# Transposes of the attention probabilities and of V on TensorE instead of the DMA queue

**Profiler page.** How to read it: one execution, slowest core, us unless ns; L and a number is a source line. 1 busy time by engine, 2 the same in 40 slices (tenths; PEclk the granted TensorE clock), 3 DMA queues, 4 the chain that set the end, 5 groups by cost and what they waited for, 6 DMA issues and landing times.

```text
span 8844.5 us, 62364 instructions; the slowest of 8 cores (8820.2 to 8844.5 us)
## 1 busy us (share of the span) xinstructions
PE 5020.2 (57%) x21760; PEld 2252.9 (25%) x21760; DVE 1653.7 (19%) x3339; ACT 1239.3 (14%) x2572; POOL 175.5 (2%) x231
## 2 busy tenths in 40 slices
PE   4465456466574655747566474664747554446555
PEld 1122222232232322313223232332313222212222
DVE  2202201112121121212212121121211211210210
ACT  1102101111111111111111111111111111101110
POOL 0000000000000000000000000000000000000000
PEclk9677777687786877868778687887868777778767
DMA  4221223111120211212111110111211002322122
GB/s 74 48 31 38 45 31 53 19 29 23 24 31 18 30 20 28 30 18 30 20 28 27 23 30 18 29 23 26 30 20 28 15 14 85 78 53 31 38 45 41
DMA packets 490403, 293.19 MB, mean 33 GB/s; under 512 B 340816, under 2 KB 474224, under 8 KB 487792
## 3 DMA queue, kind: packets, MB, share of 16 engines
q0 software_dynamic: 154192, 155.24, 12.3%
q1 hardware_dynamic: 335904, 133.97, 6.6%
HBM read 339.49 MB, written 25.17 MB: 41 GB/s over the span
## 4 chain that ended last, share of the span: by engine, by line
PE 55%; DMA 21%; DVE 11%; ACT 6%; issue 6%; DVEq 1%; ACTq 0%; SPq 0%; POOLq 0%
PE psF L648 22%; PE psF L722 15%; DMA PTs<-Pst 9%; PE psF L415 8%; ACT Pst L753 5%; PE psF L379 5%; DVE stat L740 4%; DMA f2b<-f 3%; DMA f2a<-f 3%; PE psF L797 3%; DVE Pst L774 1%; DMA Vtm<-Vfm 1%; DMA f1a<-f 1%; DMA f1b<-f 1%; DVE psF L734 1%
## 5 line engine op out<-in xcount | busy, mean ns | idle before, releaser
L648 PE MATMUL psF<-ln_fm,wsl 128*128 128x512 bf16 x8704 | 1907.2, 382 | 42.7 <-DMA wsl<-wkqv 42.7
L797 PE MATMUL psF<-PTs,Vtm 128*64 128x128 bf16 x2176 | 277.8, 310 | 2456.0 <-DMA PTs<-Pst 2456.0
L722 PE MATMUL psF<-Kb,Qb 128*128 128x512 bf16 (+3 forms) x5120 | 1356.6, 437 | 17.1 <-DVE Vfm L683 17.1
L648 PEld LDWEIGHTS psF<-ln_fm,wsl 128*128 128x128 bf16 x8704 | 861.1, 99 | 1083.9 <-issue 84.1
L797 PEld LDWEIGHTS psF<-PTs,Vtm 128*64 128x64 bf16 x2176 | 224.6, 168 | 2566.5 <-issue 2566.5
L722 PEld LDWEIGHTS psF<-Kb,Qb 128*128 128x128 bf16 x5120 | 567.8, 119 | 736.3 <-issue 471.2
L753 ACT ACTIVATE Pst<-psF,stat 128x512 bf16<-128x512 f32 (+3 forms) x640 | 399.0, 623 | 2092.0 <-DVE stat L744 2056.2
L671 ACT ACTIVATE Qb<-psF,bkqvq_sb 128x512 bf16<-128x512 f32 x512 | 351.9, 687 | 1387.4 <-PE psF L648 1387.3
L734 DVE TENSOR_TENSOR psF<-psF,mneg 128x128 f32<-128x128 f32 x256 | 76.6, 299 | 2510.1 <-PE psF L722 2510.1
L415 PE MATMUL psF<-mha,f2a 128*128 128x512 bf16 x1024 | 348.5, 517 | 327.5 <-DMA f2a<-f 319.6
L415 PE MATMUL psF<-mhb,f2b 128*128 128x512 bf16 x1024 | 345.0, 513 | 329.0 <-DMA f2b<-f 321.1
(11 more groups left out here) (101 smaller groups left out, 2043.5 us busy)
## 6 DMA issues: line engine op xcount, KB each, us to landing
wsl<-wkqv POOLq DMA_DIRECT2D x64, 1024.0 KB, 10.7
f2a<-f POOLq DMA_DIRECT2D x64, 512.0 KB, 5.3
f2b<-f POOLq DMA_DIRECT2D x64, 512.0 KB, 5.4
f1a<-f POOLq DMA_DIRECT2D x8, 1024.0 KB, 10.1
xta<-x SPq DMA_DIRECT2D x4, 2048.0 KB, 8.0
xs<-xta SPq DMA_DIRECT2D x4, 2048.0 KB, 7.4
x1t<-xs SPq DMA_DIRECT2D x4, 2048.0 KB, 8.9
xs<-x1t SPq DMA_DIRECT2D x4, 2048.0 KB, 7.8
```

Of the source, the lines that this page charges most:

```text
L648: outap=outap, ts=ts: e.matmul(outap, wsl[g][:, gw * c + 128 * jj: gw * c + 128 * jj + ofw], ln2_fm[:, 2048 * c + 512 * ts: 2048 * c + 512 ...
L722: lambda e, c=c, i=i, kw=kw, st=st, qb=qb: e.matmul(bank(st[i], kw), Qb[:, 2048 * c + 128 * qb: 2048 * c + 128 * (qb + 1)], Kb[:, 2048 * c ...
L797: lambda e, i2=i2, ob=ob, ntile=ntile: e.matmul(psF[0:64, 512 * ob: 512 * ob + 128], Vtm[:, 128 * i2: 128 * i2 + 64], PTs[:, 128 * i2: 128 ...
```

**Starting point.**

| What | Value |
|---|---|
| time, median of 3 runs | 9019.99 us (8851.02 to 9047.66) |
| time of the profiled execution | 8846.24 us |
| its span, slowest core | 8844.5 us |
| TensorE busy | 5020.2 us, 57% |
| VectorE busy | 1653.7 us, 19% |
| ScalarE busy | 1239.3 us, 14% |
| DMA queue of the transposes | 6.6% of 16 engines |
| attention stage, 1470 to 7250 us | TensorE busy 3384.59 us of 5780 |
| one block with 12 key tiles | DVE normalises from 3914.51 for 0.63 us; the transpose runs from 3915.31 for 3.64 us; the product with V starts at 3919.19 us |

**Computes.**

```python
y = jnp.einsum('bnd,hde->bhne', x, Wkqv) + bkqv[None, :, None, :]
k = y[..., :Dm]
q = y[..., Dm:2 * Dm]
v = y[..., 2 * Dm:]
A = jnp.einsum('bhnd,bhmd->bhnm', q, k) / jnp.sqrt(jnp.float32(Dm))
A = jnp.where(mask[None, None], A, -jnp.inf)      # causal
A = jax.nn.softmax(A, axis=-1)
sa = jnp.einsum('bhnm,bhmd->bnhd', A, v).reshape(Bm, Nm, Dm)
return sa @ Wp + bp
```

**Change tried.** Both DMA transposes are replaced by TensorE transposes against the identity, four tiles of 128 x 128 to a group, into the two halves of the PSUM tile `psT`; one VectorE copy empties each group. The helper `psT_group` that does this was in the kernel already and serves the FFN and the projection. A block needs (number of key tiles + 3) // 4 groups, and V needs 4 groups per head. `PTs` gets a second buffer, `Vtm` shrinks to 64 columns per tile, and the memset of the unused rows of `Vfm` is gone. The exponentiation of block qb now waits for the TensorE transposes of block qb - 2 instead of the DMA.

```diff
-                sch.emit("sync", lambda e: e.dma_start_transpose(
-                    Vtm[:].rearrange("p (i q) -> p i q", i=16),
-                    Vfm[:].rearrange("p (i k) -> p i k", i=16)),
-                    waits=[("sV", vfm_done), ("sT", av_done.get((h - 1, 15), 0)),
-                           ("sIO", sch.cnt["sIO"])],
-                    inc="sIO", inc_amt=16)
+                for vg in range(4):
+                    tiles = [
+                        (lambda e, col, i2=4 * vg + q: e.transpose(
+                            psT[:, col: col + 128],
+                            Vfm[:, 128 * i2: 128 * (i2 + 1)], ident[:]))
+                        for q in range(4)]
+                    psT_group(tiles,
+                              lambda e, col, vg=vg: e.tensor_copy(
+                                  Vtm[:, 256 * vg: 256 * (vg + 1)].rearrange(
+                                      "p (s v) -> p s v", s=4),
+                                  psT[:, col: col + 512].rearrange(
+                                      "p (s v) -> p s v", s=4)[:, :, 0:64]),
+                              waits_extra=[("sV", vfm_done),
+                                           ("sT", av_done.get((h - 1, 15), 0))])
...
-                    sch.emit("sync", lambda e, par=par, ntile=ntile: e.dma_start_transpose(
-                        PTs[:, 0: 128 * ntile].rearrange("p (i q) -> p i q", i=ntile),
-                        Pst[par][:, 0: 128 * ntile].rearrange("p (i k) -> p i k", i=ntile)),
-                        waits=[("sV", nrm),
-                               ("sT", av_done.get((h, qb - 1),
-                                      av_done.get((h - 1, 15), 0))),
-                               ("sIO", sch.cnt["sIO"])],
-                        inc="sIO", inc_amt=16)
+                    PTs = PTs2[par]
+                    for tg in range((ntile + 3) // 4):
+                        cnt4 = min(4, ntile - 4 * tg)
+                        tiles = [
+                            (lambda e, col, i2=4 * tg + q, par=par: e.transpose(
+                                psT[:, col: col + 128],
+                                Pst[par][:, 128 * i2: 128 * (i2 + 1)], ident[:]))
+                            for q in range(cnt4)]
+                        psT_group(tiles,
+                                  lambda e, col, tg=tg, cnt4=cnt4, PTs=PTs: e.tensor_copy(
+                                      PTs[:, 512 * tg: 512 * tg + 128 * cnt4],
+                                      psT[:, col: col + 128 * cnt4]),
+                                  waits_extra=[("sV", nrm),
+                                               ("sT", av_done.get(
+                                                   (h, qb - 2),
+                                                   av_done.get((h - 1, 15), 0)))])
...
                         if i2 == 0:
-                            w = [("sIO", pt_io),
+                            w = [("sV", max(ptv, vtm_done)),
                                  ("sS", bankS[ob]), ("sV", bankV[ob])]
```

More of the change, by code:

```diff
@@ L594, in build_program @@
             Vfm = p2.enter_context(nc.sbuf_tensor("Vfm", [128, 2048], BF16))
-            Vtm = p2.enter_context(nc.sbuf_tensor("Vtm", [128, 2048], BF16))
+            Vtm = p2.enter_context(nc.sbuf_tensor("Vtm", [128, 1024], BF16))
             Pst = [p2.enter_context(nc.sbuf_tensor(f"Pst{i}", [128, 2048], BF16))
                    for i in range(2)]
-            PTs = p2.enter_context(nc.sbuf_tensor("PTs", [128, 2048], BF16))
+            PTs2 = [p2.enter_context(nc.sbuf_tensor(f"PTs{i}", [128, 2048], BF16))
+                    for i in range(2)]
             wsl = [p2.enter_context(nc.sbuf_tensor(f"wsl{i}", [128, 4096], BF16))
@@ L607, in build_program @@
             bankV = {b: m1["sV"] for b in range(6)}
-            sch.emit("vector", lambda e: e.memset(Vfm[64:128, :], 0.0),
-                     waits=list(entry2), inc="sV")
             g_consumed = {}
-            vt_io_prev = [0]
             exp_piece = {}
@@ L686, in build_program @@
                                              bkqv_sb[0:64, 17 * h + 16: 17 * h + 17]),
-                                         waits=[("sT", mmj), ("sV", v_init),
-                                                ("sIO", vt_io_prev[0])],
+                                         waits=[("sT", mmj), ("sV", v_init)],
                                          inc="sV")
@@ L696, in build_program @@
                 vfm_done = max(ev[(16, ts)][1] for ts in range(4))
-                sch.emit("sync", lambda e: e.dma_start_transpose(
-                    Vtm[:].rearrange("p (i q) -> p i q", i=16),
-                    Vfm[:].rearrange("p (i k) -> p i k", i=16)),
-                    waits=[("sV", vfm_done), ("sT", av_done.get((h - 1, 15), 0)),
-                           ("sIO", sch.cnt["sIO"])],
-                    inc="sIO", inc_amt=16)
-                vtm_done_io = sch.cnt["sIO"]
-                vt_io_prev[0] = vtm_done_io
+                for vg in range(4):
[12 more added lines that the diff above has]
+                                           ("sT", av_done.get((h - 1, 15), 0))])
+                vtm_done = sch.cnt["sV"]
                 for qb in range(16):
@@ L758, in build_program @@
                                  waits=[("sV", mxd),
-                                        ("sIO", tr_done.get((h, qb - 2), 0))],
+                                        ("sT", tr_done.get((h, qb - 2), 0))],
                                  inc="sS")
@@ L779, in build_program @@
                     ntile = qb + 1
-                    sch.emit("sync", lambda e, par=par, ntile=ntile: e.dma_start_transpose(
-                        PTs[:, 0: 128 * ntile].rearrange("p (i q) -> p i q", i=ntile),
-                        Pst[par][:, 0: 128 * ntile].rearrange("p (i k) -> p i k", i=ntile)),
-                        waits=[("sV", nrm),
-                               ("sT", av_done.get((h, qb - 1),
-                                      av_done.get((h - 1, 15), 0))),
-                               ("sIO", sch.cnt["sIO"])],
-                        inc="sIO", inc_amt=16)
-                    pt_io = sch.cnt["sIO"]
-                    tr_done[(h, qb)] = pt_io
+                    PTs = PTs2[par]
[14 more added lines that the diff above has]
+                                                   av_done.get((h - 1, 15), 0)))])
+                    tr_done[(h, qb)] = sch.cnt["sT"]
+                    ptv = sch.cnt["sV"]
                     ob = st[1]
@@ L793, in build_program @@
                         if i2 == 0:
-                            w = [("sIO", pt_io),
+                            w = [("sV", max(ptv, vtm_done)),
                                  ("sS", bankS[ob]), ("sV", bankV[ob])]
                         sch.emit("tensor",
-                                 lambda e, i2=i2, ob=ob, ntile=ntile: e.matmul(
+                                 lambda e, i2=i2, ob=ob, ntile=ntile, PTs=PTs: e.matmul(
                                      psF[0:64, 512 * ob: 512 * ob + 128],
-                                     Vtm[:, 128 * i2: 128 * i2 + 64],
+                                     Vtm[:, 64 * i2: 64 * (i2 + 1)],
                                      PTs[:, 128 * i2: 128 * (i2 + 1)],
```

**Forecast.** The prediction took one serial chain per block of queries in the attention loop, no engine, as the limit. It summed 8846 - 230 (probabilities) - 40 (V) - 85 (clock) = 8490 us, range 8230 to 8680 us.

**After the run.** Change in run time: -3.3%.

The changed kernel is faster. The ratio to the kernel before is 0.9673, with a 95% interval of 0.9633 to 0.9713. The profiled execution took 8554.04 us (span 8552.3 us) beside 8846.24 us before, 292 us less. The median of the 10 runs is 8559.89 us; 9037.4 us is the median of before.

A forecast was written before the change was run, and what follows sets the result against it.

The forecast's parts named there:

- The cost of the DMA way, 3.5 us a block: Attention chain: DMA transposes of the probabilities, 3.1 us plus 0.4 us of hand-overs a block, 896 us in all.
- The cost of the TensorE way, 2.6 us a block: Same place in the chain: 0.6 us to fill plus 2.5 groups at 0.79 us each, 666 us in all.
- the forecast of 230 us for the probabilities: Attention chain: moving the probabilities' transposes from DMA, 896 us, to TensorE, 666 us, saves 230 us.
- V, a gain of 40 us: Transpose of V in the attention: 16 x 3.0 = 48 us on TensorE instead of 88 us by DMA.
- The clock, a gain of 85 us: After the softmax: transposes use up part of TensorE's 6 us at clock 0.50; up to 1.7 us a long block, 85 counted.
- The way to no gain that I named: Groups without overlap cost 1.3 us, a block 3.9 us, no clock gain: about 8910 us; within 2% 0.10, slower 0.03.

**Why the prediction was right in direction and too low in time.**

The direction and the main mechanism were right; the forecast of 8490 us was 64 us too low beside the 8554 us of the profiled execution, and a forecast ratio of 0.960 lies outside the measured interval of 0.9633 to 0.9713. That it came so near is in part luck: the probabilities gave about 100 us more than forecast, V 70 us less and the clock 85 us less.

**The main cause of the outcome.** Each of the 256 blocks of the attention is one serial chain, scores, softmax, transposes, product with V, and TensorE works in order, so the latency of the transposes is paid in full. The DMA transposes took 3.5 us of it; the TensorE groups take 2.2 us. The first number is the idle time before the product, 2456.0 us, less the 1559.2 us that the changed kernel waits for the softmax alone, over 256 blocks. The second is 44.1 us (transposes waiting for copies) + 296.9 us + 219.4 us, over 256. With the probabilities alone on TensorE the kernel took 8515.6 us, 331 us less than before: they carry the whole gain. With the DMA transposes put back beside them, so that nothing waits for their result, the kernel took 8584 us: it is the latency, not the traffic. The Trainium skill (page "VectorE: DVE Perf Modes", section "The three transpose paths") gives 390 ns for a 128x128 bf16 transpose on TensorE and 1309 ns for one by DMA; the traces agree on the order, with 3.5 beside 2.2 us for a block of 8.5 tiles on average, copies included.

**The cost of the DMA way, 3.5 us a block,** was right.

**The cost of the TensorE way, 2.6 us a block,** was too high; it is 2.2 us. I took the pace of the existing groups of four transposes, 0.79 us, whose VectorE operation adds two tensors (687 ns for 512 columns). Here it is a copy, 425 ns for 512 columns, and in a block of 12 key tiles the three groups started 0.67 us apart on average. That made the forecast of 230 us for the probabilities about 100 us too small; the run that moved them alone gained 331 us.

**V, a gain of 40 us,** was wrong in sign. The changed kernel transposes V ahead of the first scores of a head, which costs TensorE 30 us over the 16 heads. With V alone on TensorE the attention stage of cores 4 to 7 took 22 to 30 us longer than before. With V alone put back on the DMA the kernel was 38 us faster than the changed one, 28 us of it in the attention, because the transpose then runs beside the scores and the softmax, and TensorE waited for it for only 24.7 us. A share of the chain was read as a price: the chain put 1%, 88 us, on V's DMA, but taking that DMA away shortened TensorE's wait by only 23 us.

**The clock, a gain of 85 us,** is the step that failed outright: it was zero. The step said that transposes ahead of the product with V would use up part of the time that TensorE stays at half clock after the softmax; the 85 us were not worked out from rows. The scores took 1356.6 us before and 1357.3 us after, at a mean granted clock of 0.72 in both, though TensorE idles a third less ahead of them. Single blocks went both ways. The windows (length, busy us of TensorE, its weight loads, VectorE, ScalarE and GpSimd, granted clock, DMA share, GB/s) of the kernel before, in a block where the product with 7 key tiles starts at 2706.4 us:

```profile
2706.40:2710.00 3.60, 3.60 (x14) 1.69 (x15) 0.00 (x0) 0.27 (x1) 0.00 (x0) 0.50 0.00 0
2710.00:2712.20 2.20, 2.20 (x10) 0.78 (x8) 0.00 (x0) 0.00 (x0) 0.00 (x0) 1.00 0.00 0
```

and of the changed kernel in the same block of a head, from the first transpose on:

```profile
2659.40:2666.90 7.50, 6.51 (x26) 3.07 (x27) 0.78 (x2) 0.27 (x1) 0.00 (x0) 0.50 0.00 0
2666.90:2668.10 1.20, 1.18 (x6) 0.33 (x4) 0.00 (x0) 0.00 (x0) 0.00 (x0) 1.00 0.00 0
```

TensorE resumed at half clock in both (1.2 GHz). In the kernel before it got its full clock 3.6 us later, in the changed one 7.5 us later: the transposes and the wait for their copies came on top of the low-clock time instead of using it up. In some long blocks it was different. In the changed kernel a block of 12 tiles resumed at 2742.8 us and its windows read:

```profile
2742.80:2747.00 4.20, 3.00 (x25) 2.38 (x25) 1.27 (x3) 0.00 (x0) 0.00 (x0) 0.50 0.00 0
2747.00:2750.00 3.00, 3.00 (x14) 1.31 (x14) 0.00 (x0) 0.27 (x1) 0.00 (x0) 0.70 0.00 0
2750.00:2753.66 3.66, 3.66 (x22) 1.68 (x20) 0.00 (x0) 0.00 (x0) 0.00 (x0) 1.00 0.00 0
```

Here a mean of 0.70 over 3.0 us means that the full clock came 1.8 us into that window, 6.0 us after the resumption, and the transposes took up 2.8 us of that. In the kernel before, the block of 12 tiles whose product started at 3919.19 us had its full clock 6.0 us after it as well. Averaged over the 16 heads and five cores, the scores behind 9 and 10 key tiles took 6.8 and 7.1 us instead of 6.2 and 6.2 us, and those behind 12 and 15 tiles took 6.7 and 7.8 us instead of 7.3 and 8.5 us. Over all blocks gains and losses cancel; why they do so almost exactly stays open. That pauses set this clock is shown by a run that kept TensorE busy through the softmax with extra matmuls: the granted clock in the attention went from 0.79 to 0.97, the scores from 1357 to 1049 us, and the kernel to 8139 us. With half of the extra matmuls the scores still took 1340 us. With every transpose of the probabilities issued twice the scores took 1309 us but the transposes 507 us, and the attention got 63 us longer. The Trainium skill (page "TensorE: Matmul & The Clock Gate", Part 4, PE-mode transpose) says that transposes don't count as busy for the clock in the way matmuls do. The unchanged scores agree with that. The run with doubled transposes doesn't: in a block of 15 key tiles TensorE ran 30 transposes in 3.6 us behind a pause of 8.6 us, and nothing else, and the clock rose to full before the product with V began. So the measurement decides: transposes do count, and at the size of this change they gave nothing over all blocks. Whether as many matmuls in their place would have raised the clock sooner was not tried.

**The way to no gain that I named,** a group of transposes and its copy taking 1.3 us without overlap, did not come about. In the 12-tile block the second group's transposes ran beside the first copy, and 3 groups took 2.8 us in all.

The terms add up as follows: 336 us less ahead of the product with V, 30 us more for V, 0 for the clock make 306 us, and the attention stage of the profiled core got 309 us shorter. The first FFN of that core was 19 us longer and the last stages 2 us shorter, which leaves the measured 292 us.

**What to carry to other kernels.**

In a loop where each step waits for the one before, price a DMA transpose by its whole latency, and compare it with groups on TensorE and their copies; but leave on the DMA what is not needed until later, as V here. Take the price of an eviction (the VectorE operation that empties PSUM) from one with the same operation and operand types, and read a wait over all its occurrences, not from one. Don't count on a shorter pause to bring the clock back: measure the low-clock work itself before and after. In such a chain, keeping TensorE busy through the pause was worth 415 us, more than the change itself.

**What the runs showed of the hardware that I had not expected.**

- Shortening TensorE's pauses did not raise the clock of the work behind them, filling them did: with the idle time before the transposes at 1603 us the scores took 1357 us, at 943 us they took 1340 us, and at 315 us, with extra matmuls in most of each pause, they took 1049 us.
- In a block of medium length the clock rose 3.6 us after TensorE resumed before the change and 7.5 us after it with the change, so less idle time can mean a longer stretch at half clock.
- Transposes alone brought the full clock: after 8.6 us of idle time and 3.6 us with 30 transposes the granted clock went from 0.50 to 1.00 before any other matmul had run.
- DMA transposes off the chain, whose result nobody reads, still cost 30 us of 8554 us, 17 of it in the scores of the slowest core; the attention of the eight cores got 5 to 45 us longer.
